# Query heads that leave transposed, a mixture routed between them, and a shared part cut in two

## The chip, the cores and the metric

One core of one Trainium2 chip runs the kernel. The metric is device time in microseconds (us), the median of several executions of one program that holds the whole computation.

## The reference

A small audio tower: three residual parts over T = 3000 tokens (8 sequences of 375) of width 512. What the kernel must compute, cut to its core:

```
h = _ln(shared(nx) + sum_over_top2(expert(nx)), post_g, post_b)   # token mixture: nx = LN(x), 640 wide
q, k, v = LN(h) @ Wq.T + bq, ...          # 16 query heads, 4 key/value heads of 128
sq, sk  = elu(q) + 1, elu(k) + 1
kv      = einsum('bhsd,bhse->bhde', sk, v)
attn    = einsum('bhsd,bhde->bhse', sq, kv) / (sq . sum_s(sk) + 1e-6)
h       = h + attn @ Wo.T
xf      = LN(h)                                                    # last mixture
probs   = softmax(xf @ gate_w.T)          # 8 experts, the 2 best, weights rescaled to sum 1
out     = sum over the 2 best of weight * swiglu_expert(xf)        # hidden 352
sh      = silu(xf @ shw_gate) * (xf @ shw_up) @ shw_down           # hidden 704, all tokens
h       = h + out + sigmoid(xf @ shgate_w) * sh
```

All of it is float32. A matrix product is done as three products of rounded float32 parts (`three`, L74 to 78): hi by hi, hi by lo, lo by hi. So each operand has to be split into a hi (ScalarE, a copy into the rounded type) and a lo (VectorE, the subtraction).

## The kernel before, in words

The program is a row of stages. Each stage is a block of its own with its own semaphores, and all engines meet between two of them. Within a stage each engine runs a list of instructions in a fixed order, written by hand; a wait on a semaphore holds up all that stands behind it on that engine. A sequence is three tiles of 125 tokens; transposed it has 376 columns (one of them padding, `BN`).

- **Token routing** (`tok_route_phase`, L866): LayerNorm of x, transposes, the shared part of the token mixture, router logits, choice of the experts (two sequences at a time, `choose`, `find_slots`), and the expert weights of the token mixture, split as they arrive (`split_w`). On ScalarE `split_w(b + 1)` stands ahead of `root(b + 2)`, the softmax Exp and `keep(b)`; on VectorE `choose(b // 2)` stands ahead of `normalise(b + 2)`; on TensorE `ranks` stands ahead of `shared_half(b, 0)`.
- **Token experts** (`tok_expert_phase`, L1397) and **join** (`join_phase`, L1647): the token mixture's experts; then its combination, the second LayerNorm, keys, values and the sums of the attention. These are left as they are, but for `unit_tables` (L1360), which the first of them calls.
- **Query stage** (`query_phase`, L2091): 128 heads, 16 for each sequence, in a loop of 32 that is written out (the first 32 heads stand ahead of the loop). For head n TensorE does 12 matmuls for the queries (weights held, 376 columns of x), then for head n-1 `attend`: 9 matmuls with the query tokens held and 130 columns of k'v moving, the sum of the keys as one extra column, so the result has tokens in its rows and the norm in a column. Then three transposes for head n-2 and 9 matmuls of 512 columns with Wo for head n-3. ScalarE: Relu (L2299), Exp (L2301), the hi copy of q (L2305), the hi copy of the transposed result (L2311). VectorE: min, sum, q_lo, the norm plus 1e-6, its reciprocal over 125x3 (L2348), the product, a_lo, and after 16 heads the addition onto h (L2361). The weights arrive in 16 pieces of 1024 columns in a ring of two buffers, four of them before the first head and 12 in the first 12 heads; each is split by ScalarE (L2289) and VectorE (L2321).
- **Last mixture, shared part** (`moe_phase`, L93, called with tag "ffn"): for each sequence LayerNorm, transposes, split, router logits, choice, slots, scatter of the token ids into the experts' lists (GpSimd, L387), and beside it the shared SwiGLU in 6 chunks of the hidden width. The result of all tokens stays in SBUF (`rt_base`, 24 tiles of 125x512).
- **Experts** (`expert_phase`, L2368): tables of which expert each unit of 256 slots belongs to (VectorE), then 31 units: gather, three matrix products, store of y.
- **Combine** (`combine_phase`, L2758): for 24 tiles GpSimd gathers the two rows of y of each token (ring of four), VectorE adds them with their weights onto `rt_base` (L2785), ScalarE's queue stores them.

Of the kernel before, what the change touches and what calls it, by code (L numbers as in the profile page):

```python
# [14 lines left out]
ALU = mybir.AluOpType  # L15
# [11 lines left out]
B = 8  # L27
# [8 lines left out]
BN = 376  # L36

# [53 lines left out]


def moe_phase(nc, x_src, w1_cols, w2_rows, hidden_sizes, router, router_b, ln_g, ln_b, post_g, post_b, ident_dram,  # L93
              dst, tag, routes=None, xn_d=None, upper_dram=None, ids_d=None):

    tok = ln_g is not None
    HS = hidden_sizes
    NC = len(HS)
    K = x_src.shape[1]
    KT = K // P
    NR = router.shape[1]
    EPS_IN = 1e-6 if tok else 1e-5
    NB = 2 if K > 512 else 1
    NW = NC if tok else 1  # L120
    N = BT * TP


    ROUTER, LOGITS, SOFTMAX, EXP, TOP_A, TOP_B = KT, KT + 1, KT + 1, KT + 2, KT + 3, KT + 4
    STATS, ROOT, NORM = range(NC - 5, NC - 2) if tok else (0, 0, NC - 3), NC - 2, NC - 1
    RANKS = TOP_B + 1

    POST_STATS, POST_ROOT, POST = 1, 2, range(3, 3 + BT)

    with Semaphores(nc) as sems, ExitStack() as ctx:  # L130
        def sb(name, shape, dt=F32):
            return ctx.enter_context(nc.sbuf_tensor(f"{tag}_{name}", shape, dt))

        def sem(name):
            return sems.new(f"{tag}_{name}")

        w1_hi = sb("w1_hi", [P, NC, KT, 2, P], F32R)
        w1_lo = sb("w1_lo", [P, NC, KT, 2, P], F32R)
        w2_hi = sb("w2_hi", [P, NC, D], F32R)
        w2_lo = sb("w2_lo", [P, NC, D], F32R)  # L140
        if not tok:
            upper = sb("upper", [TP, TP])
            ones = sb("ones", [TP, TP])
            hots = sb("hots", [TP, 2, BT, E])
            both = sb("both", [TP, BT, E])
            pos = sb("pos", [TP, BT, E])
            prod = sb("prod", [TP, BT, E])
            slot_f = sb("slot_f", [TP, BT])
            slots = sb("slots", [TP, 2, 2, BT], I32)
            tid_f = sb("tid_f", [TP, BT])  # L150
            tids = sb("tids", [TP, 2, BT], I32)
            zero_i = sb("zero_i", [P, SLOTS // P], I32)
            small = sb("small", [1, 2])
        RING = 2 if tok else 4
        raw = sb("raw", [P, RING, KT * P])
        x_hi = sb("x_hi", [P, 2, KT, BN], F32R)
        x_lo = sb("x_lo", [P, 2, KT, BN], F32R)
        xn = sb("xn", [TP, 2, BT, K])
        acc = sb("acc", [TP, 2, BT, D]) if tok else routes["base"]
        sil = sb("sil", [P, 2, BN])  # L160
        hid = sb("hid", [P, 2, BN])
        h_hi = sb("h_hi", [P, 2, BN], F32R)
        h_lo = sb("h_lo", [P, 2, BN], F32R)
        ident = sb("ident", [P, P])
        r_raw = sb("r_raw", [P, KT, NR])
        r_hi = sb("r_hi", [P, KT, NR], F32R)
        r_lo = sb("r_lo", [P, KT, NR], F32R)
        st = sb("st", [TP, BT, NB, 6])
        mv = sb("mv", [TP, BT, 2])
        ve = sb("ve", [TP, BT])  # L170
        rs = sb("rs", [TP, BT])
        tmp = sb("tmp", [TP, BT])
        fence = sb("fence", [1, 4])
        lg = sb("lg", [TP, BT, NR])
        pr = sb("pr", [TP, BT, E])
        key = sb("key", [TP, BT, E])
        one = sb("one", [TP, BT, E])
        red = sb("red", [TP, BT])
        tops = [sb("top1", [TP, BT]), sb("top2", [TP, BT])]
        comb = sb("comb", [TP, 2, BT, NW])  # L180
        iota = sb("iota", [TP, E])
        xf = sb("xf", [P if tok else NR, N])
        rT = xf[0:NR, :]
        if tok:
            gb = sb("gb", [P, 2, KT])
            post = sb("post", [TP, 2, D])
            rb = sb("rb", [TP, E])
            post_st = sb("post_st", [TP, BT, 6])
            post_mv = sb("post_mv", [TP, BT, 2])
            post_ve = sb("post_ve", [TP, BT])  # L190
            post_rs = sb("post_rs", [TP, BT])
            post_tmp = sb("post_tmp", [TP, BT])
        gu = ctx.enter_context(nc.psum_tensor(f"{tag}_gu", [P, 2, 2, 512], F32))
        dn = ctx.enter_context(nc.psum_tensor(f"{tag}_dn", [P, BT, 512], F32))
        tp = ctx.enter_context(nc.psum_tensor(f"{tag}_tp", [P, 512], F32))
        rt = tp[0:NR, 0:BN]
        lt = tp[0:TP, BN:BN + BT * NR]


        const_in = sem("const_in")  # L200
        x_in = [sem("x_in0"), sem("x_in1")]
        acc_in = [sem("acc_in0"), sem("acc_in1")]
        w_in = [sem(f"w_in{i}") for i in range(RING)]
        stored = [sem("stored0"), sem("stored1")]
        xn_out = [sem("xn_out0"), sem("xn_out1")]
        pads = sem("pads")
        iota_done = sem("iota_done")
        bn_done = sem("bn_done")
        aggr_done = sem("aggr_done")
        var_done = sem("var_done")  # L210
        sqrt_done = sem("sqrt_done")
        xn_done = sem("xn_done")
        tr_full = sem("tr_full")
        xf_done = sem("xf_done")
        xhi_done = sem("xhi_done")
        xlo_done = sem("xlo_done")
        rhi_done = sem("rhi_done")
        rlo_done = sem("rlo_done")
        rt_full = sem("rt_full")
        rt_done = sem("rt_done")  # L220
        lg_full = sem("lg_full")
        lg_done = sem("lg_done")
        mx_done = sem("mx_done")
        ex_done = sem("ex_done")
        gate_done = sem("gate_done")
        whi_done = sem("whi_done")
        wlo_done = sem("wlo_done")
        gu_full = sem("gu_full")
        sil_done = sem("sil_done")
        h_done = sem("h_done")  # L230
        hhi_done = sem("hhi_done")
        hlo_done = sem("hlo_done")
        dn_full = sem("dn_full")
        acc_done = sem("acc_done")
        post_bn = sem("post_bn")
        post_aggr = sem("post_aggr")
        post_var = sem("post_var")
        post_sqrt = sem("post_sqrt")
        post_done = sem("post_done")
        norm_chain = sem("norm_chain")  # L240
        top_chain = sem("top_chain")
        post_chain = sem("post_chain")
        setup_chain = sem("setup_chain")
        tables = sem("tables")
        both_done = sem("both_done")
        sums_full = sem("sums_full")
        sums_read = sem("sums_read")
        slots_done = sem("slots_done")
        slot_chain = sem("slot_chain")
        ids_zero = sem("ids_zero")  # L250
        ids_out = [sem("ids_out0"), sem("ids_out1")]
        summed = sem("summed")

        def at_time(b, par, c, time, ahead, least=None):


            out = []
            for late in range(2):
                u = b + (ahead - late)
                if time == c + late * NC and not (isinstance(u, int) and not (ahead if least is None else least) <= u < B):  # L260
                    out.append((u, (par + ahead - late) % 2))
            return out

        def sequences(eng, body):

            body(0, 0)
            body(1, 1)
            with eng.Fori(2, B - 3, 2) as i:
                for par in range(2):
                    body(i + par, par)  # L270
            body(B - 2, 0)
            body(B - 1, 1)

        def parity(par, c):

            return (par * NC + c) % 2

        def rank_of(z):

            return gu[0:TP, z, 1, BN:BN + BT * E]  # L280

        def total_of(z):
            return gu[0:TP, z, 1, BN + BT * E:BN + 2 * BT * E]

        def pieces(c):

            h, out = HS[c], []
            for p in range(3 * c, 3 * c + 3):
                buf, half = raw[:, p % RING, :], p % 3
                if half < 2:  # L290
                    out.append((p, buf.rearrange("p (k n) -> p k n", n=P)[:, :, 0:h], w1_hi[:, c, :, half, 0:h],
                                w1_lo[:, c, :, half, 0:h]))
                else:
                    out.append((p, buf[0:h, 0:D], w2_hi[0:h, c, :], w2_lo[0:h, c, :]))
            return out

# [7 lines left out]
        def _(sp):  # L304
            sp.dma_start(xn[:, 0], rows(x_src, 0)).then_inc(x_in[0], 16)

            def weights(c):
                for p, to, _, _ in pieces(c):
                    if p >= RING:
                        sp.wait_ge(wlo_done, p - RING + 1)  # L310
# [2580 lines left out]
```

## Time and profile before

| what | value |
|---|---|
| median of three runs | 2558.52 us (2557.83 to 2560.08) |
| the profiled execution | 2564.34 us, its span 2562.6 |
| TensorE (PE) matmul busy | 2012.4 us, 79% |
| weight loads (PEld), beside it | 1787.0 us, 70% |
| VectorE (DVE) | 1411.3 us, 55% |
| ScalarE (ACT) | 1004.3 us, 39% |
| GpSimd (POOL) | 403.0 us, 16% |

The busy share of TensorE in 40 equal slices of the span (a digit is tenths, 9 is 90% or more), and under it its granted clock in the same slices (tenths of full speed):

```
PE   4654499439994999999999955777779499999940
PEclk9766699769997999999999986888889699999975
```

How to read it: the span is divided over six stages, so a share of the span is a mean over parts with different limits. The query stage is the run of nines in the slices 12 to 23, the shared part of the last mixture the sevens behind it, the experts the second run of nines, and the combine stage the last slice and a half. PE is time with a matmul in the array, also at the lower clock.

### The profile page before, as it was taken

Reading aid. Unit: us, or ns where it says so; the run is one execution under the profiler, and the core shown is the slowest. Engines: PE = TensorE matmul, PEld = TensorE weight load, DVE = VectorE, ACT = ScalarE, POOL = GpSimd, SP = SyncE. Lnnn points to the kernel's source line nnn. Section 1 sums busy time; section 2 is a strip of 40 time slices with the busy share of each in tenths; the row PEclk is TensorE's granted clock in tenths of the full one; section 3 lists DMA queues with packets and bytes.
Section 4 is the critical chain, followed back from the end, with each engine's and each line's share of the span. In section 5 each row is a group of like instructions: output and inputs, shape, how many; then the busy total and the mean of one; then the engine's idle time right before and its main releaser. Section 6 shows DMA issues by size and latency. Waiting matters only on the chain. (4 is left out here: it accounts for less than half of the span.)

```text
span 2562.6 us, 36207 instructions
## 1 busy us (share of the span) xinstructions
PE 2012.4 (79%) x11992; PEld 1787.0 (70%) x11992; DVE 1411.3 (55%) x3164; ACT 1004.3 (39%) x1866; POOL 403.0 (16%) x462
## 2 busy tenths in 40 slices
PE   4654499439994999999999955777779499999940
PEld 3543399326774999999999944666668399999940
DVE  4543255368853655555555535555556466666633
ACT  3543366234543433333333313222222166666620
POOL 0223433222100000000000000111111222212135
PEclk9766699769997999999999986888889699999975
DMA  4443366545524211011101014111110367777736
GB/s 145 128 116 85 83 186 182 144 140 164 193 86 146 92 57 58 8 51 58 57 2 57 13 45 135 37 37 37 37 39 11 126 215 239 246 230 234 236 120 202
DMA packets 148875, 286.55 MB, mean 112 GB/s; under 512 B 39838, under 2 KB 51390, under 8 KB 148732
## 3 DMA queue, kind: packets, MB, share of 16 engines
q1 hardware_dynamic: 96948, 188.51, 22.0%
q0 software_dynamic: 40096, 65.54, 9.9%
q10 hardware_dynamic: 11688, 30.65, 3.6%
q8 instruction: 83, 1.36, 0.2%
q14 instruction: 60, 0.49, 0.1%
HBM read 198.66 MB, written 85.76 MB: 111 GB/s over the span
## 5 line engine op out<-in xcount | busy, mean ns | idle before, releaser
L76 PE MATMUL ex_gu<-ex_x_hi,ex_w_hi 128*128 128x256 f32 x744 | 210.8, 283 | 3.8 <-issue 3.8
L78 PE MATMUL ex_gu<-ex_x_hi,ex_w_lo 128*128 128x256 f32 x744 | 210.9, 283 | 0.0
L77 PE MATMUL ex_gu<-ex_x_lo,ex_w_hi 128*128 128x256 f32 x744 | 210.1, 282 | 0.0
L76 PE MATMUL q_qp<-q_x_hi,q_wq_hi 128*128 128x376 f32 x512 | 172.3, 336 | 32.1 <-DVE q_wq_lo L2321 30.2
L2299 ACT ACTIVATE q_rel<-q_qp,q_bias 128x376 f32<-128x376 f32 x128 | 73.6, 575 | 264.6 <-PE q_qp L78 264.6
L78 PE MATMUL q_qp<-q_x_hi,q_wq_lo 128*128 128x376 f32 x512 | 172.6, 337 | 0.0
L77 PE MATMUL q_qp<-q_x_lo,q_wq_hi 128*128 128x376 f32 x512 | 172.3, 337 | 0.0
L76 PE MATMUL q_wp<-q_wo_hi,q_a_hi 128*125 128x512 f32 x384 | 161.2, 420 | 0.1
L2333 DVE TENSOR_SCALAR q_ex<-q_qp,q_bias 128x376 f32<-128x376 f32 x128 | 77.8, 608 | 138.5 <-ACT q_rel L2299 137.9
L78 PE MATMUL q_wp<-q_wo_hi,q_a_lo 128*125 128x512 f32 x384 | 151.7, 395 | 0.0
L77 PE MATMUL q_wp<-q_wo_lo,q_a_hi 128*125 128x512 f32 x384 | 151.6, 395 | 0.0
L76 PE MATMUL ffn_gu<-ffn_x_hi,ffn_w_hi 128*128 128x376 f32 (+1 forms) x384 | 137.5, 358 | 4.1 <-DVE rt_next L704 4.1
L76 PEld LDWEIGHTS ex_gu<-ex_x_hi,ex_w_hi 128*128 128x128 f32 x744 | 135.4, 182 | 5.8 <-issue 4.4
L2224 POOL DMA_DIRECT2D h<-q_res x8 | 10.3, 1292 | 819.9 <-DVE q_res L2361 819.9
L77 PEld LDWEIGHTS ex_gu<-ex_x_lo,ex_w_hi 128*128 128x128 f32 x744 | 135.5, 182 | 1.2
L78 PEld LDWEIGHTS ex_gu<-ex_x_hi,ex_w_lo 128*128 128x128 f32 x744 | 135.5, 182 | 0.0
L77 PE MATMUL ffn_gu<-ffn_x_lo,ffn_w_hi 128*128 128x376 f32 (+1 forms) x384 | 132.9, 346 | 0.0
L78 PE MATMUL ffn_gu<-ffn_x_hi,ffn_w_lo 128*128 128x376 f32 (+1 forms) x384 | 132.4, 345 | 0.0
L76 PEld LDWEIGHTS q_qp<-q_x_hi,q_wq_hi 128*128 128x128 f32 x512 | 97.3, 190 | 38.7 <-issue 33.0
L2621 DVE TENSOR_TENSOR ex_w_lo<-ex_w_raw,ex_w_hi 128x704 fp32r<-128x704 f32 x124 | 110.1, 890 | 17.2 <-ACT ex_w_hi L2618 16.5
L2336 DVE TENSOR_TENSOR q_rel<-q_rel,q_ex 128x376 f32<-128x376 f32 x128 | 70.5, 550 | 74.9 <-ACT q_ex L2301 74.9
L2338 DVE TENSOR_TENSOR q_q_lo<-q_rel,q_q_hi 128x376 fp32r<-128x376 f32 x128 | 70.5, 551 | 74.8 <-ACT q_q_hi L2305 74.8
(387 smaller groups left out, 5971.3 us busy)
## 6 DMA issues: line engine op xcount, KB each, us to landing
ex_w_raw<-ffn_w SPq DMA_DIRECT2D x31, 1408.0 KB
ex_w_raw<-ffn_w SPq DMA_DIRECT2D x31, 512.0 KB
y<-ex_y ACTq DMA_DIRECT2D x31, 512.0 KB
tok_y<-te_y SPq DMA_DIRECT2D x27, 512.0 KB
tr_xn<-x SPq DMA_DIRECT2D x8, 937.5 KB
tok_xn<-tr_xn SPq DMA_DIRECT2D x8, 937.5 KB
xT_hi<-kv_x_hi SPq DMA_DIRECT2D x8, 752.0 KB, 6.1
xT_lo<-kv_x_lo SPq DMA_DIRECT2D x8, 752.0 KB, 12.7
```

What stands on the lines that cost most here:

```text
L76: eng.matmul(out, w_hi, x_hi, start=first, stop=False)
L77: eng.matmul(out, w_hi, x_lo, start=False, stop=False)
L78: return eng.matmul(out, w_lo, x_hi, start=False, stop=last)
L2224: pool.dma_start(rows(dst, b + par), res[:, par]).then_inc(stored[par], 16)
L2299: nc.scalar.activation(rel[:, z, :], qp[:, z, 0:BN], ACT.Relu, bias=bias[:, h:h + 1]).then_inc(rel_done, 1)
L2333: nc.vector.tensor_scalar(ex[:, z, :], qp[:, z, 0:BN], bias[:, h:h + 1], 0.0, ALU.add, ALU.min).then_inc(mn_done, 1)
L2336: nc.vector.tensor_tensor(rel[:, z, :], rel[:, z, :], ex[:, z, :], ALU.add).then_inc(sq_done, 1)
L2338: nc.vector.tensor_tensor(q_lo[:, z, :], rel[:, z, :], q_hi[:, z, :].bitcast(F32), ALU.subtract).then_inc(qlo_done, 1)
L2621: nc.vector.tensor_tensor(lo, raw, hi.bitcast(F32), ALU.subtract).then_inc(w1lo_done, 1)
```

## The change

- `tok_route_phase`: three calls change places (below). `unit_tables` is cut into three functions (`units_of_counts`, `unit_places`, `token_rows`) that do the same in the same order.
- `query_phase` becomes `attend_phase`, written out for all 128 heads. The attend step is turned round: k'v (128 columns), and the sum of the keys repeated in 128 columns, are held, and 376 columns of q move. So a head leaves with its channels in its rows, and the norm stands in all 128 rows: no transposes, but a reciprocal over 128x376. There is one pair of PSUM banks for the two results. Relu and Exp are computed as exp(-relu(-q-b)), and the sum of two by one instruction with add and max. The ring of weights has three buffers.
- The routing of the last mixture is done in the same stage: after sequence s has ended, its addition, LayerNorm, transposes (of 128 columns, at steps 6, 8, 10, 12), logits (one step later), softmax, choice, ranks and slots are issued between the heads of the next sequence, at the steps below. Its transposed splits, its LayerNorm and h are stored to HBM.
- `moe_phase`'s shared part becomes `shared_phase`, called twice: "fa" for the sequences 0 and 1 ahead of the experts (its result is added onto h in HBM; the unit tables of the experts are made there), "fb" for the other six behind the experts. The last 64 hidden columns of gate and of up are merged into one pass of 128. In "fb" GpSimd gathers rows of y in a ring of four tiles, and VectorE adds them to the sequence once its shared part is complete; `combine_phase` goes.

The core of the diff:

```diff
@@ tok_route_phase
-                if b % 2 == 0 and b:
-                    ranks(b // 2 - 1)
...
                 shared_half(b, 0)
+                if b % 2 == 0 and b:
+                    ranks(b // 2 - 1)
...
-                split_w(b + 1)
                 if b + 2 < B:
                     root(b + 2)
...
                 keep(b)
+                split_w(b + 1)
...
+                if b + 2 < B:
+                    normalise(b + 2)
                 if b % 2:
                     choose(b // 2)
-                if b + 2 < B:
-                    normalise(b + 2)
@@ attend_phase
+    ADD, STATS, ROOT, NORM, TURN, CHOOSE, RANK, SLOT = 2, 3, 3, 5, 6, 14, 16, 17
+    STEPS = NHEADS + SLOT + 1
...
+            def attend(n):                      # TensorE: waits for q_lo of head n and at of head n - 1
...
+            for n in range(STEPS):
+                if n < NHEADS:
+                    queries(n)
+                if 1 <= n <= NHEADS:
+                    attend(n - 1)
+                for k in range(KT):
+                    if ended(n, TURN + 2 * k) is not None:
+                        transposes(ended(n, TURN + 2 * k), k)
+                    if ended(n, TURN + 2 * k + 1) is not None:
+                        logits(ended(n, TURN + 2 * k + 1), k)
+                if ended(n, RANK) is not None:
+                    ranks(ended(n, RANK))
+                if 3 <= n < NHEADS + 3:
+                    project(n - 3)
...
+            for n in range(STEPS):              # ScalarE
+                if n < NHEADS:
+                    power(n)
+                if 1 <= n <= NHEADS:
+                    norms(n - 1)
+                if n < NHEADS:
+                    split_q(n)
...                                             # split_f(s, k)
+                if 1 <= n <= NHEADS:
+                    split_a(n - 1)
+                if ended(n, ROOT) is not None:
+                    root(ended(n, ROOT))
+                if ended(n, CHOOSE) is not None:
+                    softmax(ended(n, CHOOSE))
+                if n < len(LATER):
+                    split(len(START) + n)
...
+            def invert(n):                      # VectorE
+                dve.wait_ge(nrm_done, n + 1)
+                v.reciprocal(nrm[:], nrm[:]).then_inc(rec_done, 1)
...
+                if n < NHEADS:
+                    features(n)
+                if 1 <= n <= NHEADS:
+                    invert(n - 1)
+                if n < NHEADS:
+                    split_q(n)
+                if 1 <= n <= NHEADS:
+                    weigh(n - 1)
...                                             # split_f, gather_logits
+                if 1 <= n <= NHEADS:
+                    split_a(n - 1)
+                if ended(n, ADD) is not None:
+                    finish(ended(n, ADD))
...                                             # statistics, normalise, softmax, choose, find_slots
+                if n < len(LATER):
+                    split(len(START) + n)
@@ shared_phase
+            for m in range(NS):                 # TensorE
+                for c in range(CH):
+                    gate_up(m, c)
+                    if m or c:
+                        down(*divmod(m * CH + c - 1, CH))
...
+                v.tensor_tensor(h_lo[ps, n % 2, :], hid[ps, n % 2, :], h_hi[ps, n % 2, :].bitcast(F32),
+                                ALU.subtract).then_inc(hlo_done, 1)
+                if m and c == 1:
+                    keep(m - 1)
+                if join and m and c >= 3:
+                    for o in ended(m - 1)[c - 3:c - 2]:
+                        combine(o)
@@ build
-    query_phase(...)
-        moe_phase(...)
-        expert_phase(nc, xn, ffn_w1, ffn_w2, routes, ident, ids, y)
-        combine_phase(nc, y, routes, out)
+        attend_phase(...)
+        shared_phase(nc, fT_hi, fT_lo, ffn_sh1, ffn_sh2, h2, EARLY, routes, "fa")
+        expert_phase(nc, xn, ffn_w1, ffn_w2, routes, ident, ids, y)
+        shared_phase(nc, fT_hi, fT_lo, ffn_sh1, ffn_sh2, h2, [u for u in range(B) if u not in EARLY], routes, "fb", y,
+                     out)
```

`keep` multiplies the three tiles of down's result with the gate and adds h (one VectorE instruction each); `down(m, 0)` waits for it, since there is one set of PSUM banks. `ended(n, j)` is the sequence whose last head lies j steps back.

## Rows read from the trace of the kernel before

**Rows 1.** Windows, by stage: window, length, busy PE, PEld, DVE, ACT, POOL, clock, DMA, GB/s.

```profile
0.00:775.80 775.80, 525.14 (x2898) 433.05 (x2898) 420.52 (x941) 341.31 (x595) 181.73 (x210) 0.83 0.46 138
775.80:1524.00 748.20, 702.23 (x4224) 644.84 (x4224) 412.28 (x936) 269.62 (x528) 10.34 (x8) 0.97 0.15 51
1524.00:2014.00 490.00, 359.93 (x1832) 308.77 (x1832) 262.74 (x747) 126.15 (x216) 63.16 (x69) 0.86 0.18 48
2014.00:2468.80 454.80, 425.13 (x3038) 400.32 (x3038) 279.78 (x492) 267.19 (x527) 86.43 (x128) 0.97 0.67 219
2468.80:2562.60 93.80, 0.00 (x0) 0.00 (x0) 36.00 (x48) 0.00 (x0) 61.34 (x48) 0.50 0.65 197
```

**Rows 2.** Timeline, PE, one head: start, duration, instruction, out<-in, shape.

```profile
1484.05 0.33 PE L76 MATMUL q_qp<-q_x_hi,q_wq_hi 128*128 128x376 f32 x1
...
1486.11 0.23 PE L76 MATMUL q_op<-q_kv_hi,q_q_hi 128*125 128x130 f32 x1
...
1487.05 0.51 PE L2265 MATMUL q_tp<-q_ident,q_at 125*128 125x125 f32 x3
1487.31 0.48 PE L76 MATMUL q_wp<-q_wo_hi,q_a_hi 128*125 128x512 f32 x1
...
1489.48 0.33 PE L76 MATMUL q_qp<-q_x_hi,q_wq_hi 128*128 128x376 f32 x1
```

**Rows 3.** Timeline, token routing (in brackets the idle time before, and who ended it).

```profile
134.60 1.27 ACT L1165 ACTIVATE tk_w_hi<-tr_raw 128x1280 fp32r<-128x1280 f32 x1 [10.04 <-DMA tr_raw<-tok_w]
...
208.78 1.51 PE L1064 MATMUL tr_tp<-tr_ident,tr_xn 125*128 125x125 f32 x6 [21.94 <-DVE tr_xn L1252]
```

**Rows 4.** Lines, query stage: count | busy us, mean ns | idle before, releaser.

```profile
L2299 ACT ACTIVATE q_rel<-q_qp,q_bias 128x376 f32<-128x376 f32 x128 | 73.6, 575 | 264.6 <-PE q_qp L78 264.6
...
L2321 DVE TENSOR_TENSOR q_wo_lo<-q_raw,q_wo_hi 128x1024 fp32r<-128x1024 f32 x8 | 9.7, 1216 | 0.4 <-ACT q_wo_hi L2289 0.4
```

**Rows 5.** Timeline, ACT and DVE, one head of the query stage.

```profile
1482.13 0.52 ACT L2301 ACTIVATE q_ex<-q_ex 128x376 f32<-128x376 f32 x1 [0.68 <-DVE q_ex L2333]
1482.68 0.55 DVE L2336 TENSOR_TENSOR q_rel<-q_rel,q_ex 128x376 f32<-128x376 f32 x1 [0.58 <-ACT q_ex L2301]
...
1483.81 0.55 DVE L2338 TENSOR_TENSOR q_q_lo<-q_rel,q_q_hi 128x376 fp32r<-128x376 f32 x1 [0.58 <-ACT q_q_hi L2305]
1484.28 0.15 DVE L2347 TENSOR_SCALAR q_rn<-q_op 125x3 f32<-125x3 f32 x1
```

**Rows 6.** Single lines, reciprocals: count, least/mean/most ns, first and last start; shapes.

```profile
L86 DVE RECIPROCAL kv_rs<-kv_rs x16: 156/167/176, 530.7 to 725.1; 125x3 f32<-125x3 f32 x16
...
L2348 DVE RECIPROCAL q_rn<-q_rn x128: 175/176/179, 813.4 to 1503.1; 125x3 f32<-125x3 f32 x128
...
L1303 DVE RECIPROCAL tr_red<-tr_red x4: 191/191/192, 84.4 to 245.5; 125x6 f32<-125x6 f32 x4
```

**Rows 7.** LayerNorm and choice: timeline rows, and a row of lines.

```profile
1549.58 1.87 DVE L602 BATCH_NORM_STATS2 ffn_st<-ffn_xn 125x6 f32<-125x512 f32 x3
...
698.34 1.28 ACT L1909 ACT_TABLE_LOAD   x1
...
L658 DVE TENSOR_REDUCE ffn_red<-ffn_key 125x3 f32<-125x24 f32 x16 | 2.8, 178 | 0.6
```

**Rows 8.** Windows, a gap on PE among the experts, and the time behind it.

```profile
2049.40:2051.90 2.50, 0.23 (x2) 0.26 (x3) 2.04 (x4) 2.50 (x6) 0.18 (x1) 0.98 0.27 92
2051.90:2055.30 3.40, 3.40 (x18) 3.40 (x18) 1.47 (x3) 0.39 (x1) 2.66 (x3) 0.51 0.34 87
```

**Rows 9.** Timeline, ends of the query stage, of the shared part, of the experts' tables.

```profile
1509.81 1.89 DVE L2361 TENSOR_TENSOR q_res<-q_wp,q_res 125x512 f32<-125x512 f32 x3 [3.10 <-PE q_wp L78]
...
2002.83 1.18 POOL L387 DMA_INDIRECT ids<-ffn_tids,ffn_slots  x1 [0.30 <-issue]
...
2020.84 0.41 SPq L2479 DMA_DIRECT2D ex_w_raw<-ffn_w  x1
```

**Rows 10.** Windows, the start of the query stage.

```profile
776.00:801.00 25.00, 0.00 (x0) 0.00 (x0) 4.84 (x4) 4.23 (x4) 0.00 (x0) 0.50 0.65 201
```

More of the change, by code:

```diff
@@ L1357, in _, with units_of_counts @@
             v.tensor_copy(routes["count"][:], rank[:, 0:E])
-def unit_tables(link, v, dve, count, thr, uiota, unit, maxc, nu, region, tiles, slot_f, row, table_done):
+def units_of_counts(link, v, count, thr, uiota, maxc, nu, tiles):
     over, units, uinc, uge, uexp, ublk, shift, starts, in_region, rowf, uexp_i, ublk_i = tiles
@@ L1373, in unit_tables, with unit_places @@
                          uiota[:].unsqueeze(2).broadcast_to((TP, nu, E)), ALU.is_le))
+def unit_places(link, v, dve, uiota, maxc, nu, tiles, table_done):
+    over, units, uinc, uge, uexp, ublk, shift, starts, in_region, rowf, uexp_i, ublk_i = tiles
+    last = uinc[:, 0]
     link(v.tensor_reduce(uexp[:], uge[:], AX.X, ALU.add))
@@ L1384, in unit_tables, with token_rows @@
     v.tensor_copy(ublk_i[:], ublk[:]).then_inc(table_done, 1)
+def token_rows(link, v, unit, tiles, slot_f, row):
+    over, units, uinc, uge, uexp, ublk, shift, starts, in_region, rowf, uexp_i, ublk_i = tiles
     link(v.scalar_tensor_tensor(out=shift[:], in0=units[:], scalar=-float(unit), in1=starts[:], op0=ALU.mult,
@@ new lines, in attend_phase @@
+        pr = sb("pr", [TP, BT, E])
+        key = sb("key", [TP, BT, E])
+        hots = sb("hots", [TP, 2, BT, E])
+        both = sb("both", [TP, BT, E])
+        pos = sb("pos", [TP, BT, E])
+        prod = sb("prod", [TP, 2, BT, E])
+        red = sb("red", [TP, BT])
+        tops = [sb("top1", [TP, BT]), sb("top2", [TP, BT])]
+        slots = sb("slots", [TP, 2, NT], I32)
+        tids = sb("tids", [TP, NT], I32)
+        zero_i = sb("zero_i", [P, SLOTS // P], I32)
+        small = sb("small", [1, 2])
@@ L2139, in query_phase @@
+        ids_out = sem("ids_out")
+        tables = sem("tables")
+        signs = sem("signs")
         whi_done = sem("whi_done")
@@ L2281, in _, with queries @@
-            steps(pe, body)
+            def queries(n):
+                b, h, z = n // NH, n % NH, n % 2
+                if h == 0:
+                    pe.wait_ge(b_in[b % 2], 64 * (b // 2 + 1))
+                if n >= 2:
+                    pe.wait_ge(sq_done, n - 1)
+                if b == 0 and h % QH == 0:
+                    pe.wait_ge(wlo_done, PIECES.index(("q", h // QH, KT - 1)) + 1)
+                hd = slice(h * HD, (h + 1) * HD)
+                for k in range(KT):
+                    mm = three(pe, qp[:, z, 0:BN], wq_hi[:, k, hd], wq_lo[:, k, hd], x_hi[:, b % 2, k, :],
+                               x_lo[:, b % 2, k, :], k == 0, k == KT - 1)
+                mm.then_inc(q_full, 1)
@@ new lines, in project @@
+            def project(n):
+                b, h, z = n // NH, n % NH, n % 2
+                pe.wait_ge(alo_done, n + 1)
+                if b == 0 and h % OH == 0:
+                    pe.wait_ge(wlo_done, PIECES.index(("o", h // OH)) + 1)
+                if h == 0 and b:
+                    pe.wait_ge(res_done, b * BT)
+                for i in range(BT):
+                    tk = slice(i * TP, (i + 1) * TP)
+                    mm = three(pe, wp[0:TP, i, :], a_hi[:, z, tk], a_lo[:, z, tk], wo_hi[:, h, :], wo_lo[:, h, :],
+                               h == 0, h == NH - 1)
+                mm.then_inc(wo_full, 1)
@@ new lines, in logits, with ranks @@
+            def logits(s, k):
+                pe.wait_ge(flo_done, s * KT + k + 1)
+                for t in range(BT):
+                    tk = slice(t * TP, (t + 1) * TP)
+                    mm = three(pe, lt[:, t * NRP:(t + 1) * NRP], f_hi[:, k % 2, tk], f_lo[:, k % 2, tk], r_hi[:, k, :],
+                               r_lo[:, k, :], True, True)
+                mm.then_inc(lt_full, 1)
+            def ranks(s):
+                pe.wait_ge(both_done, s + 1)
+                pe.matmul(rank, upper[:], both[:].rearrange("p t e -> p (t e)"), start=True, stop=False)
+                pe.matmul(rank, ones[:], cum[:, s * BT:(s + 1) * BT, :].rearrange("p t e -> p (t e)"), start=False,
+                          stop=True).then_inc(rank_full, 1)
@@ L2314, in _ @@
-            steps(act, body)
+            act.wait_ge(ids_zero, 32)
+            a.activation(r_hi[:], r_raw[:], ACT.Copy).then_inc(rhi_done, 1)
+            act.wait_ge(signs, 2)
+            for n in range(STEPS):
[5 more added lines that the diff above has]
+                    split_q(n)
+                for k in range(KT):
+                    if ended(n, TURN + 2 * k) is not None:
+                        split_f(ended(n, TURN + 2 * k), k)
+                if 1 <= n <= NHEADS:
[6 more added lines that the diff above has]
+                    split(len(START) + n)
@@ new lines, in statistics @@
+            def statistics(s):
+                for t in range(BT):
+                    dve.wait_ge(res_done, s * BT + t + 1)
+                    v.bn_stats(st[:, t, :], res[:, s % 2, t, :]).then_inc(stats, 1)
+                for t in range(BT):
+                    dve.wait_ge(stats, s * 2 * BT + BT + t)
+                    v.bn_aggr(mv[:, t, :], st[:, t, :]).then_inc(stats, 1)
+                dve.wait_ge(stats, (s + 1) * 2 * BT)
+                v.tensor_scalar(ve[:], mv[:, :, 1], 1e-5, None, ALU.add).then_inc(var_done, 1)
@@ L2709, in _ @@
         def _(dve):
-            v = nc.vector
-            link = Link(dve, chain)
-            dve.wait_ge(tables, 4)
-            link(v.tensor_tensor(count[:], routes["next"][:], starts[:], ALU.subtract))
-            link(v.tensor_tensor(over[:], count[:].unsqueeze(2).broadcast_to((TP, E, MAXC)),
-                                 thr[:].unsqueeze(1).broadcast_to((TP, E, MAXC)), ALU.is_gt))
-            link(v.tensor_reduce(units[:], over[:], AX.X, ALU.add))
-            usrc, step, uz = units[:], 1, 0
```

1537 lines of the change are left out of this document (608 added, 929 removed).

## The prediction, made blind

> **What bounds the kernel now.** I read the page's share of busy time and its strips, then the windows by stage, then one head of the query stage on each engine, then the waits at the edges of the stages. The windows [rows 1] show what bounds each stage. In the query stage (775.8 to 1524.0) TensorE is busy 702 of 748 us and VectorE 412: TensorE bounds it. In the last mixture's shared part (1524 to 2014) it is busy 360 of 490, so 130 us are lost there to routing waits, to the start and to the tail. In the combine stage it does nothing for 93.8 us, and GpSimd, which issues the gathers, is busy 61. The change goes for these last two: 584 us in which TensorE has 360 us of work.
>
> One head of the query stage [rows 2]: queries 1484.05 to 1486.11 = 2.06 us for 12 matmuls of 376 columns (0.172 each), attend to 1487.05 (0.94), transposes to 1487.31 (0.26), project to 1489.48 (2.17 for 9 matmuls of 512, 0.241 each); period 5.43. ScalarE and VectorE follow with slack.
>
> **The change part by part.** All against the profiled execution: span 2562.6, with 1.7 us around it 2564.3; the median of the runs is 5.8 below that, so I take my difference off 2558.5.
>
> *1. Token routing (first stage), reordered.* At three odd sequences TensorE waits for xn, at most 21.94 us [rows 3]. VectorE does the choice, with its wait for ScalarE's Exp, ahead of the normalisation; ScalarE stands ahead of the Exp in a weight split that waits for its DMA (10.04 us at 134.60, [rows 3]). The change puts Exp and normalisation ahead of both. Three such waits are at most 66 us; transfers and the split itself remain (the next expert needs those weights), so I take a third: **-20**. Bounds: -35 if the DMA is not late next, +5 if it is and keep() only shifts.
>
> *2. Attend stage, the head itself.* TensorE: 12 x 0.172 + 6 attend matmuls of 376 columns (1.03) + 2.17 = 5.26, no transposes: 0.17 less per head, x128 = -22. But VectorE and ScalarE now carry a chain that loops: one pair of op banks, so attend(n) waits for at(n-1); and at(n) depends on Relu, Exp, features, reciprocal, split and product that stand in order. Prices: Relu 0.575 [rows 4], Exp and copies 0.52, two-operand VectorE work 0.55 at 376 columns; from one engine to the other 0.03 (Exp ends 2.65, the addition starts 2.68); a VectorE instruction that waits for nothing new starts 0.08 before the one ahead of it ends (split ends 1484.36, next 1484.28) [rows 5]. The new one is the **reciprocal over 128x376** in place of 125x3. The trace has it at 3 columns, 176 ns, and at 6, 191 ns [rows 6]: 5 ns a column, which leaves 161 fixed, so 0.161 + 376 x 5 = **2.04, I take R = 2.1**. Low end: as a plain two-operand pass, 0.55. High end: the other row at 3 columns has mean 167; 167 to 191 is 8 ns a column, R = 3.15. I take the pair with the narrow spreads (175/176/179 and 191/191/192). The loop from at to at: split 0.52, Relu 0.575, Exp 0.52, features 0.60, R, split 0.55, product 0.54, three handoffs of 0.03 less four overlaps of about 0.08: 3.06 + R = 5.2. TensorE's 5.26 just wins: -22 stands, with almost no slack left in either. At R = 0.55 the head is TensorE's anyway and nothing is gained; at 3.15 it is rival B.
>
> The Trainium skill, "VectorE: DVE Perf Modes", section "First, the fixed hardware budget", says that the reciprocal runs as an iterative divide with a repeat count of 8. If each count were one cycle of the 0.96 GHz that its section "Specifications" gives, that would be by estimate 8.3 ns a column and R 3.3: rival B's side. The narrow rows, at 5 ns a column [rows 6], speak against it; the mean of 167 does not.
>
> *3. Routing folded into the attend stage.* The work (LayerNorm, 4 x transposes, splits and logits, softmax, two choices, slots) is no longer a stage, but it is issued in order in the same VectorE and ScalarE queues, at the end of a step, ahead of the next head's Relu and features. A step with X of it on VectorE has an interval of about 2.5 + R + X = 4.65 + X (the four other passes of the head, 0.54 to 0.60 each, their handoffs, and the reciprocal; the ScalarE work of the next head runs beside X), so it adds X less 0.6. From the rows [rows 7]: final addition 1.9 for three tiles (q_res), statistics 1.87 + 0.8 with aggregation, a small reduction 0.18 + 0.03 to the next. So per sequence: addition +1.3; statistics 2.7 with the root and the reload of the Exp table (1.28) that stands before the next Exp, +4.7; normalisation 2.5, +1.9, and transposes that wait for it, +0.5; choice 1.3 and 2.7, +0.6 and +2.1; slots 1.25, +0.6; TensorE's own transposes, logits and ranks, 4 x (0.27 + 0.98) + 0.4 = 5.4 (logits: nine small matmuls, like the old attend's nine in 0.94). The sum is 17.1; about 1.1 of slack is used again in the steps after: 16 a sequence, x7 = **+112** (the eighth falls in the tail). Low end: only TensorE's 5.4, +38. High end +150, when each delay is paid on both engines.
>
> Also: the first 12 steps carry a weight piece each, 1.22 on VectorE [rows 4] and a copy of as many columns on ScalarE: 0.9 a step over the slack, **+10** (0 if TensorE still waits for the weights themselves then, as now; 25 if both engines' pieces add up). TensorE idles 2 to 5 us at most of these places, and after 2.5 us of idleness its granted clock was 0.51 for the next 3.4 us [rows 8], 1.2 of 2.4 GHz, so 1.7 us of work lost: for one such gap a sequence **+10** (bounds 0 and +50, for four a sequence). The tail: the last sequence's routing after the last head has nothing beside it: addition and statistics 4.6, root and normalisation 2.8, four rounds at 4.4 (transposes 0.3, two splits 1.1, logits 1, gathering 0.3, and the steps' waits), choice and slots 6.9, then the scatter of ids. The last id scatter before issued at 2002.83 and the stage ended at 2014.0 [rows 9, 1]: 11 us. With six scatters of 1.2 ahead of that: 51 to 55, against 14 now (last addition 1509.81 to 1524.0): **+40**. Attend stage: -22 + 112 + 10 + 10 + 40 = **+150**, 898 us.
>
> *4. Shared part, in two halves.* Per sequence: 11 half-chunks x 12 x 0.172 = 22.7 and 6 x 9 down matmuls at 0.241 = 13.0: 35.7 [rows 2]. Between two sequences down(m,0) waits for keep(m-1), which stands on VectorE behind the next chunk's split: 3 a time. Start: before the first matmul of the query stage 25 us passed with nothing on TensorE [rows 10], and here the weight splits follow: 32, later 36. Early half: 32 + 2 x 35.7 + 3 + 3 (unit tables on VectorE) + 14.6 to the end of the stores = 124. Late half: 36 + 6 x 35.7 + 5 x 3 + 6 (gathers late) + 16 (keep, product, store) = 287. The gathers are hidden: 6 a sequence at 1.3 (combine window: 48 in 61.34) are 7.7 of 38 us; the VectorE additions, 0.75 each, too. Sum 411 in place of 490.0 + 93.8: **-173**. If the gathers are not hidden, +30 to +60 (rival E).
>
> *5. Expert stage* without its tables: its first weight transfer was issued at 2020.84 [rows 9], 6.8 after the stage began: **-7**.
>
> Sum: -20 + 150 - 173 - 7 = **-50**: about **2508 us**.
>
> **The rivals.**
> B, slower: the reciprocal is dear. At R = 3.15 the loop is 6.21 and VectorE sets the pace of all 128 heads: 0.95 x 128 = +122 over the forecast; TensorE's routing work (5.4 a sequence) and some of its stalls then fit beside, about -28. +95: 2603. It decides against the change from R = 2.8 on (loop 5.87: 0.61 x 128 = 78, less 28). For it: the mean of 167, and no row at hundreds of columns. Against: the narrow rows.
> C, the routing hides wholly: TensorE loses only 5.4 a sequence: 112 becomes 38: 2434. For it: VectorE is busy only 412 of the query stage's 748 us [rows 1]. Against: what is in order ahead of features delays them, and the loop has 0.06 of slack.
> D, no overlaps and more slow clock: the loop is 3.38 + R = 5.5, 0.25 x 128 = +32, and three more slow spells a sequence, 3 x 1.7 x 7 = +36, partly the same time: 2555, no change.
> E, the combine is not hidden in the late half: the first gathers wait for nothing but the start, but keep, product and store of a sequence stand in one VectorE queue with the chunks: +30 to +60, 2540 to 2565. Against: VectorE's load there is some 26 of 38 us.
>
> **How the numbers follow.** Forecast 0.50 (its own range 2450 to 2560, from -20's bounds, the +38 to +150 of the routing and the clock), B 0.22, C 0.08, D 0.14, E 0.06. 0.2% is 5 us, about what the spread of the runs (2557.8 to 2560.1) can tell from none. Faster: 0.48 of the forecast's, all of C, half of D and a bit of E and B: 0.68; same 0.06; slower 0.26. For 8 in 10 the range takes in B's centre and C's: 2440 to 2615.
>
> **What would show it.** Reciprocal of 128x376 in the profile after: near 2.1 (above 2.8: B). Between two heads without routing 5.26 on TensorE. Steps 2 to 6, 13 to 17 after a sequence longer by the X above; the gaps named "DVE at" or "DVE q_lo". A tail of about 50 us without heads. The stages after: 756, 898, 124, 448, 287. It is wrong if the head's period isn't near 5.3 or if the late half takes above 310.

## The result and the profile after

The changed kernel takes 2651.55 us (median of 4 runs, 2649.13 to 2654.42) against 2558.47 for the kernel before: ratio 1.0363, interval 1.0345 to 1.0381. It is slower by 3.6%; the forecast was 2% faster, and the time lies above the range.

The changed kernel by stage, in the columns of [rows 1]: token routing to join, attend, early half, experts, late half.

```profile
0.00:759.00 759.00, 531.76 (x2898) 433.58 (x2898) 419.84 (x941) 340.63 (x595) 179.09 (x211) 0.84 0.47 141
759.00:1689.40 930.40, 771.27 (x3874) 687.64 (x3874) 691.47 (x1090) 376.33 (x723) 60.76 (x69) 0.91 0.22 61
1689.40:1793.90 104.50, 75.31 (x372) 68.09 (x372) 33.74 (x69) 23.65 (x41) 0.39 (x4) 0.86 0.29 101
1793.90:2242.20 448.30, 424.75 (x3038) 400.63 (x3038) 273.09 (x465) 267.80 (x527) 86.11 (x125) 0.97 0.67 223
2242.20:2647.50 405.30, 230.68 (x1116) 207.88 (x1116) 95.97 (x152) 47.67 (x89) 60.04 (x48) 0.79 0.33 95
```

Set against the forecast's stages (756, 898, 124, 448, 287): 759, 930, 104, 448, 405. Three hold within 20 us; the attend stage is 32 over, the late half **118 over**. Of its 405 us TensorE works 231, and the waits of TensorE in that half say for what it stood (in us: total, times, longest):

```profile
PE fb_gu L77 <- DMA fb_x_lo<-fT_lo: 136.9, 5, 61.2
PE fb_dn L77 <- DVE fb_base L2160: 15.2, 5, 3.0
PE fb_dn L77 <- DVE fb_h_lo L2196: 12.6, 2, 12.4
```

It waited for x, an ordinary load of a tensor that was finished in the attend stage. SyncE's queue there, between two sequences and at the place of the longest wait (start, duration, issue):

```profile
2407.88 0.29 SPq L2011 DMA_DIRECT2D out<-fb_base  x1
2418.96 0.27 SPq L2007 DMA_DIRECT2D fb_base<-h  x1
2419.28 0.57 SPq L2001 DMA_DIRECT2D fb_x_hi<-fT_hi  x1
...
2469.36 0.29 SPq L2011 DMA_DIRECT2D out<-fb_base  x1
2481.21 0.27 SPq L2007 DMA_DIRECT2D fb_base<-h  x1
2482.05 0.27 SPq L2011 DMA_DIRECT2D out<-fb_base  x1
2506.69 0.25 SPq L2007 DMA_DIRECT2D fb_base<-h  x1
2506.99 0.57 SPq L2011 DMA_DIRECT2D out<-fb_base  x1
2521.36 0.25 SPq L2007 DMA_DIRECT2D fb_base<-h  x1
2521.66 0.56 SPq L2001 DMA_DIRECT2D fb_x_hi<-fT_hi  x1
```

Each store of a finished sequence (L2011) first waits for VectorE's sum. It is followed by the load of a base into the same buffer (L2007), which waits until the store has landed, 11 to 25 us; only behind it stands the load of x (L2001), for the sequence that TensorE needs next. Before sequence five there are three such pairs in a row. The waits of SyncE's queue in that half, and TensorE's wait before the last sequence, ahead of whose x stands a store but no load of a base:

```profile
SPq L2011 <- DVE fb_base L2177: 273.6, 7, 61.9
SPq L2007 <- DMA out<-fb_base: 72.7, 5, 24.4
...
2588.93 0.68 PE L77 MATMUL fb_gu<-fb_x_hi,fb_w_hi 128*128 128x376 f32 x1 [11.44 <-DMA fb_x_lo<-fT_lo]
```

So the order costs TensorE in two ways: with the wait for the sum alone x is still 11 us late, and the landings add up to 73. The chain of waits says the same:

```profile
2482.05 24.62 DMA out<-fb_base
2506.99 14.36 DMA out<-fb_base
2521.66 0.56 SPq L2001
2522.26 14.09 DMA fb_x_lo<-fT_lo
2536.39 0.68 PE fb_gu L77
```

In the attend stage the reciprocal (in the page's list of costliest groups the first) and what it does to a head:

```profile
L1770 DVE RECIPROCAL q_nrm<-q_nrm 128x376 f32<-128x376 f32 x128 | 319.1, 2493 | 5.0 <-ACT q_nrm L1688 4.8
```

R is 2.493 us, not 2.1. The plain heads (no routing, no weight piece) follow each other at 5.475, so the loop is 2.98 + R, as the forecast had it (3.06 + R). It is longer than TensorE's own head (5.26 in the forecast, 5.17 in experiment 2): VectorE and ScalarE set the pace of the plain heads and of those with routing or a weight piece on VectorE. They don't set that of the eight heads a sequence in which TensorE does transposes or logits beside its head: there it has no gap (a window in the columns of [rows 1]):

```profile
1038.00:1072.00 34.00, 34.00 (x194) 31.38 (x193) 27.65 (x35) 16.09 (x33) 0.00 (x0) 1.00 0.13 43
```

These heads take 6.15 and 5.50 in turn, here and in experiments 2, 4, 5 and 7 alike. VectorE around the step with the statistics, and the one after, in which TensorE also waits:

```profile
1001.52 2.49 DVE L1770 RECIPROCAL q_nrm<-q_nrm 128x376 f32<-128x376 f32 x1
...
1006.23 1.87 DVE L1793 BATCH_NORM_STATS2 q_st<-q_room 125x6 f32<-125x512 f32 x3
1008.14 0.62 DVE L1796 BATCH_NORM_AGGREGATE q_mv<-q_st 125x2 f32<-125x6 f32 x3
...
1011.52 0.61 DVE L1760 SCALAR_TENSOR_TENSOR q_sq<-q_qp,q_more,q_ex 128x376 f32<-128x376 f32 x1 [2.57 <-ACT q_ex L1682]
1012.05 2.49 DVE L1770 RECIPROCAL q_nrm<-q_nrm 128x376 f32<-128x376 f32 x1
...
1018.41 2.50 DVE L1770 RECIPROCAL q_nrm<-q_nrm 128x376 f32<-128x376 f32 x1 [0.81 <-ACT q_nrm L1688]
```

From one reciprocal to the next are 10.53 us, then 6.36. The 2.57 us for which VectorE waits for Exp are ScalarE's root (0.20), Relu (0.56), the reload of the table (1.28) and Exp itself (0.52).

### The profile page after: what moved, and what is told of

The parts are those of the page before. It is cut to its first block and busy times, and to the rows that moved or that the text cites. A ratio compares the mean times of both kernels' runs of the same rounds, so it can differ in the third digit from the quotient of the medians.

```text
span 2647.5 us, 33282 instructions
## 1 busy us (share of the span) xinstructions
PE 2033.8 (77%) x11298; PEld 1797.8 (68%) x11298; DVE 1514.1 (57%) x2717; ACT 1056.1 (40%) x1975; POOL 386.4 (15%) x455
## 5 line engine op out<-in xcount | busy, mean ns | idle before, releaser
L1770 DVE RECIPROCAL q_nrm<-q_nrm 128x376 f32<-128x376 f32 x128 | 319.1, 2493 | 5.0 <-ACT q_nrm L1688 4.8
L1700 ACT ACTIVATE q_a_hi<-q_at 128x376 fp32r<-128x376 f32 x128 | 66.3, 518 | 349.4 <-DVE q_at L1776 321.5
L77 PE MATMUL fb_gu<-fb_x_hi,fb_w_hi 128*128 128x376 f32 x264 | 94.5, 358 | 137.2 <-DMA fb_x_lo<-fT_lo 136.9
L78 PE MATMUL q_wp<-q_wo_lo,q_a_hi 128*125 128x512 f32 x384 | 160.4, 418 | 0.0
L79 PE MATMUL q_wp<-q_wo_hi,q_a_lo 128*125 128x512 f32 x384 | 159.8, 416 | 0.0
L2188 DVE TENSOR_TENSOR fb_hid<-fb_sil,fb_gu 128x376 f32<-128x376 f32 (+1 forms) x36 | 19.7, 546 | 237.1 <-ACT fb_sil L2124 237.1
L77 PEld LDWEIGHTS fb_gu<-fb_x_hi,fb_w_hi 128*128 128x128 f32 x264 | 53.5, 203 | 143.1 <-DMA fb_x_lo<-fT_lo 139.2
L77 PE MATMUL q_op<-q_q_hi,q_kv_hi 128*128 128x376 f32 x256 | 91.7, 358 | 59.4 <-DVE q_at L1776 57.4
L1760 DVE SCALAR_TENSOR_TENSOR q_sq<-q_qp,q_more,q_ex 128x376 f32<-128x376 f32 x128 | 77.8, 607 | 93.6 <-ACT q_ex L1682 92.9
L2124 ACT ACTIVATE fb_sil<-fb_gu 128x376 f32<-128x376 f32 (+1 forms) x36 | 17.4, 483 | 285.2 <-PE fb_gu L79 285.2
```

Of the source, the lines that this page charges most:

```text
L77: eng.matmul(out, w_hi, x_hi, start=first, stop=False)
L78: eng.matmul(out, w_hi, x_lo, start=False, stop=False)
L79: return eng.matmul(out, w_lo, x_hi, start=False, stop=last)
L1700: a.activation(a_hi[:, n % 2, :], at[:], ACT.Copy).then_inc(ahi_done, 1)
L1760: v.scalar_tensor_tensor(out=sq[:], in0=qp[:, z, 0:BN], scalar=more[:, h:h + 1], in1=ex[:, z, :], op0=ALU.add, op1=ALU.max).then_inc(sq_do ...
L1770: v.reciprocal(nrm[:], nrm[:]).then_inc(rec_done, 1)
```

## The experiments

All are timed against the kernel before on the chip of their series, where that took 2561 to 2563 us; differences are taken between ratios (the changed kernel's is 1.0363; 0.001 is 2.6 us).

**1. x ahead of the stores.**

```diff
             for m in range(1, NS + 1):
+                if m + 1 < NS:
+                    load_x(m + 1)
                 for o in ended(m - 1):
                     store(o)
...
-                if m + 1 < NS:
-                    load_x(m + 1)
```

> The changed kernel with one thing turned round: in the shared part, SyncE's queue issues the loads of the next sequence's x ahead of the stores of the sequence before, and not behind them. Theory (queue order): in the late half TensorE waits 137 us for x, of which 18 are the start; the other four waits (26, 20, 61, 11) go, some 10 to 20 come back as waits for gathers where three sequences are combined in a row. Late half 405 down to 290 to 305, total 2651 down to 2535 to 2550, below the kernel before. Rival (gathers or the bandwidth of the transfers set the late half): the x arrives no earlier or the wait turns to the gathered rows, total 2620 or more.

Measured 2561.58, ratio 1.0004 (0.9993 to 1.0015): 92 us less than the change, and as fast as before. TensorE's waits in the late half:

```profile
PE fb_gu L77 <- DMA fb_x_lo<-fT_lo: 38.5, 2, 22.8
PE fb_dn L77 <- DVE fb_h_lo L2196: 17.5, 3, 12.3
PE fb_dn L77 <- DVE fb_base L2160: 17.2, 5, 5.0
```

The first wait, 22.8 us at the start of the half, is the same as in the change (22.7; the expectation had 18 for it and 26 for the next, which was 21.4); the other four, 114.3 us there, are one of 15.7 here. Queue order is shown as the cause; the late half, 317 us, and the total miss their ranges by 12 us. The wait that is left is where three sums stand in a row: the x of the sequence after is still behind their stores.

**2. Half of the reciprocal.**

```diff
-                v.reciprocal(nrm[:], nrm[:]).then_inc(rec_done, 1)
+                v.reciprocal(nrm[:, 0:BN // 2], nrm[:, 0:BN // 2]).then_inc(rec_done, 1)
```

> The changed kernel with the reciprocal over 188 of the 376 columns; the other columns are weighted with the norm itself, so the numbers behind it differ. Theory (the chain through VectorE sets the head): the reciprocal falls from 2.49 to about 1.33, heads without routing from 5.47 to TensorE's 5.26, heads with routing or a weight piece by up to 1.16 each; attend stage about 28 us less from the plain heads and 40 to 60 in all, total 2590 to 2612. Rival (TensorE sets the head, the chain has slack): heads stay at 5.47, total within 5 us of 2651.

Measured 2590.81, ratio 1.0123 (1.0101 to 1.0144): 61 less. The instruction (least/median/most ns), and two that follow each other in plain heads:

```profile
L1770 DVE RECIPROCAL q_nrm<-q_nrm x128: 1314/1318/1328, 786.6 to 1559.3; 128x188 f32<-128x188 f32 x128
...
865.47 1.32 DVE L1770 RECIPROCAL q_nrm<-q_nrm 128x188 f32<-128x188 f32 x1
870.64 1.32 DVE L1770 RECIPROCAL q_nrm<-q_nrm 128x188 f32<-128x188 f32 x1
```

The attend stage went from 930 to 868 us (759.9 to 1628.4). VectorE's part sets the pace, and a microsecond of R costs about 52 us, not 128: a plain head can only fall from 5.475 to TensorE's 5.17, and the eight with transposes or logits don't fall. Part of the gain was lost again: five times the normalisation waited for the store of h from the same buffer, 20.1 us in all, which in the change it did once, in the tail. Whether the chain or VectorE's load is what costs, this run can't tell; experiments 4 and 5 can.

**3. The token routing's order alone**, the three moves of the diff shown above, made in the kernel before.

> The kernel before with the token routing's three reorderings alone. Theory (they act alone, and are all of the first stages' 17 us): 2558 down by 15 to 19, to 2540 to 2543. Rival (part of the 17 us comes from elsewhere): less than 10.

Measured 2549.92, ratio 0.9951 (0.9934 to 0.9967): 8 to 17 less, between theory and rival. The next stage starts 13.2 us earlier; in the change it was 16.8, and in the ten runs built on the change, whose first stages are the same, 13.6 to 17.6. So the moves give most of it by themselves, and what the rest of the change adds is within the spread of such traces. Why less than the 48 us by which the wait for xn fell (from 96.2 in all): TensorE's waits in the first 300 us of this kernel show that a part came back as a wait for ScalarE, which was 0.6 before:

```profile
PE tr_tp L1064 <- DVE tr_xn L1252: 48.2, 8, 20.4
...
PE tr_tp L1064 <- ACT tr_xf L1156: 22.8, 6, 16.9
```

**4. The loop opened.** The numerator is copied out of its bank, two buffers for norms and numerators, engines a head further apart:

```diff
-    ADD, STATS, ROOT, NORM, TURN, CHOOSE, RANK, SLOT = 2, 3, 3, 5, 6, 14, 16, 17
+    ADD, STATS, ROOT, NORM, TURN, CHOOSE, RANK, SLOT = 3, 4, 5, 6, 8, 16, 19, 21
...
-                    pe.wait_ge(at_done, n)                 # attend
+                    pe.wait_ge(num_done, n)
...
+                a.activation(num[:, n % 2, :], op[:, 0, 0:BN], ACT.Copy).then_inc(num_done, 1)
...
-                if n < NHEADS:                             # ScalarE; VectorE alike
-                    power(n)
-                if 1 <= n <= NHEADS:
-                    norms(n - 1)
-                if n < NHEADS:
-                    split_q(n)
+                if 1 <= n <= NHEADS:
+                    split_q(n - 1)
+                if n < NHEADS:
+                    power(n)
+                if 2 <= n <= NHEADS + 1:
+                    norms(n - 2)
...
-                    split_a(n - 1)
+                    split_a(n - 3)
```

> The changed kernel with the loop of the attend stage opened: ScalarE copies the numerator out of the bank too, so that attend no longer waits for the product; norms and numerators have two buffers each; each engine works one head further behind (attend on head n-2, project on n-4), hi of q is taken a step later, and routing steps move by 1 to 4. Nothing of the work is left out, one copy of 0.55 a head is added on ScalarE. Theory (what costs is the order of a loop, not VectorE's load of about 4.5 a head and 15.6 a sequence): heads at TensorE's 5.26, a sequence at 90 to 94 in place of 106, attend stage 930 down to 800 to 840, total 2525 to 2565. Rival (VectorE's load, or the reciprocal's length by itself, sets the pace): a sequence at 100 or more, total 2600 or more.

Measured 2563.32, ratio 1.0007 (0.9997 to 1.0018): 91 less. It is the effect of the whole edit, buffers, copy and moved steps together. The attend stage is 842 us, a sequence 94.6 (from reciprocal to reciprocal over sixteen heads), both just past the theory's upper end. TensorE is busy 645 of 680 us between 860 and 1540, and waits there for VectorE alone:

```profile
PE q_wp L77 <- DVE q_a_lo L1777: 34.3, 36, 2.4
```

**5. The open loop with half of the reciprocal**, to see whether VectorE still counts:

```diff
-                v.reciprocal(nrm[:, n % 2, :], nrm[:, n % 2, :]).then_inc(rec_done, 1)
+                v.reciprocal(nrm[:, n % 2, 0:188], nrm[:, n % 2, 0:188]).then_inc(rec_done, 1)
```

> The kernel with the opened loop (x still behind the stores) and the reciprocal over 188 columns, 1.32 in place of 2.49; the other columns are weighted with the norm itself. Theory (with the loop open TensorE sets the pace and VectorE's 1.2 us a head are spare): 2563 less 0 to 20, where the closed loop gave 61. Rival (VectorE's load still sets it): 45 or more less.

Measured 2510.97, ratio 0.981 (0.9791 to 0.9829): 50 less than the open loop. The rival is right: a sequence falls from 94.6 to 88.9, which is TensorE's own work (16 x 5.17 and some 6 for the routing's matmuls). So the closed loop cost 11.4 us a sequence, and VectorE's load 5.7 more, in the steps with routing; neither alone.

**6. Both repairs.**

> The changed kernel with both repairs at once: x loaded ahead of the stores, and the attend stage's loop opened. Theory (two separate losses in two stages): the two differences add, 2651 - 90 - 88 = 2473, 2465 to 2481. Rival (one cause, as a clock or a transfer that both runs shared): less than 150 in all, 2500 or more.

Measured 2471.83, ratio 0.965 (0.963 to 0.967). From 1.0363 the two differences of 0.0359 and 0.0356 lead to 0.9648: they add.

**7. The forecast's sizes.** The first repair and a reciprocal of 313 columns.

> The changed kernel with both terms that the prediction had wrong set to its values: x loaded ahead of the stores, and the reciprocal over 313 columns (143 + 313 x 6.25 ns = 2.10 us, the R of the forecast); the other 63 columns are weighted with the norm itself, so the numbers behind it differ. Theory (these two sizes are the whole error, the rest of the sum held): heads at 5.26 without routing, 2561 less 30 to 45: 2515 to 2532, near the forecast's 2508. Rival (other terms of the sum were wrong too and cancelled): outside 2500 to 2540.

Measured 2521.91, ratio 0.9847 (0.983 to 0.9863). With R at the forecast's value and the x ahead of the stores, the kernel is 14 us from the forecast: these two are the bulk of the error. That it comes so near is in part luck. By stage the attend stage takes 888 us for 898, the early half 105 for 124 and the late half still 317 for 287; the three nearly cancel.

**8 to 11. A faster kernel.** Four steps, each on top of the one before, from both repairs on; the first makes two changes at once.

```diff
# 8: loads of x by ScalarE's queue, behind the last split of the sequence; early sequences combined one at a time
+                m = n // CH + 2
+                if c == CH - 1 and m < NS:
+                    act.dma_start(x_hi[:, m % 2].bitcast(F32), fT_hi_d[seqs[m]]).then_inc(x_in[m % 2], 16)
+                    act.dma_start(x_lo[:, m % 2].bitcast(F32), fT_lo_d[seqs[m]]).then_inc(x_in[m % 2], 16)
...
+    ORDER = [seqs[0], seqs[1], rest[0], seqs[2], rest[1]] + list(seqs[3:]) if join else list(seqs)
# 9: keep behind chunk 0
-                if m and c == 1:
+                if m and c == 0:
                     keep(m - 1)
# 10: gathers behind the weights
+                pool.wait_ge(wlo_done, NW)
# 11: ring
-    R = 4
+    R = 6
```

> The kernel with both repairs, and in the shared part's halves the loads of x go by ScalarE's queue, right behind the last split that uses the buffer; the two sequences of the early half are combined one at a time, beside the second and third sequence, not both beside one. Theory (three stores in a row, 24 and 14 us each with the load of base that waits for them, still held one x back by 23 us, and their gathers VectorE by some 10): 20 to 38 less than the two repairs, 2435 to 2455. Rival (the 23 us are the transfer of x itself, against gathers and stores): less than 10.

> As the one with the spread, and keep(m-1) stands on VectorE behind chunk 0 of the next sequence in place of chunk 1. Theory: down(m,0) waited 3 to 5 us a sequence for it (17 in the late half, 3 in the early one); the additions now end while TensorE still does gate and up of chunk 1: 14 to 20 less. Rival (VectorE then waits in order for down's last result, and holds up chunk 1's product): no change, or up to 5 more.

> As the one with keep moved, and the gathers of the late half start only when the first weights are split. Theory (the first eight gathers share the transfers with the weights: weight pieces took 12 and 24 us, and TensorE stood 18 and 12): 8 to 16 less. Rival (the weights' own amount sets their time, or the gathers then come late for the first sum): within 4, or slower.

> The best kernel so far (both repairs, spread, keep moved, gathers late) with a ring of six tiles for the gathered rows in the late half, not four. Theory (VectorE waits some 9 to 10 us for gathered rows where two sequences are combined beside one, and TensorE stands for half of it): 2417 less 8 to 14. Rival (the gathers are bound by GpSimd, 1.5 us each, and by the release of tiles, whatever the ring): within 4.

Measured, in this order: 2457.35, ratio 0.9596 (0.9577 to 0.9615), 14 less; 2431.29, 0.9494 (0.9476 to 0.9511), 26 less; 2416.65, 0.9435 (0.9419 to 0.9451), 15 less; **2410.6, 0.9406 (0.9384 to 0.9427)**, 7 less, which the intervals can't quite tell from none. The first fell short: the wait for x went (39.4 to 23.3 us, the start alone), but TensorE's waits for h_lo, ahead of which VectorE waits for gathered rows (14.0 us for 7.4), rose from 17.4 to 22.6. The second gave more than the 16 us of waits that it took away: by the two traces 19 in the late half, 3 in the early one and 3 in stages that the edit doesn't touch. The third is in its range, the last just under its own (8 to 14). The waits of the late half in the last one:

```profile
PE fb_gu L77 <- DMA fb_x_lo<-fT_lo: 18.3, 1, 18.3
PE fb_dn L77 <- DVE fb_base L2159: 9.5, 1, 9.5
PE fb_dn L77 <- DVE fb_h_lo L2195: 1.7, 2, 1.5
```

With step 10 the late half takes 264 us and the attend stage 842. So the change, with its queue, its loop and these steps repaired, ends 5.9% below the kernel before; step 11 is that kernel.

## Why the prediction was wrong, by its steps

**The step that failed is the late half of part 4**: "36 + 6 x 35.7 + 5 x 3 + 6 (gathers late) + 16". It followed TensorE, VectorE and GpSimd, and not SyncE's queue, in which the loads of x stand behind the stores. There a wait for a sum, and ahead of all but the last also one for a store's landing, holds up the x of every sequence from the third on. The term missing is 114 us of waits for x (136.9 less 22.7 at the start); taking the order away left 16 of them and gave back 92. Two other terms nearly cancel: the first matmul came 18 us after the start, not 36, and the 6 x 35.7 = 214 us of matmuls took 231, at a granted clock of 0.79 over the stage. Rival E named a late combination at the same place, but by the gathers and VectorE, with half of the price, and the runs show neither: with x there in time (the first of the steps 8 to 11) the gathers cost some 10 us, the waits for the split (22.6) less the 12.1 at the start.

**The reciprocal was mis-sized**: 2.49 for 2.1. Two instructions of 3 and 6 columns gave 5 ns a column [rows 6]; the change shows 2.493 at 376, and experiment 2 1.318 at 188: 6.25 ns a column and 143 fixed. The row of 3 columns at a mean of 167, which the forecast put aside, would have given 8. Where the forecast's two engines stood 0.06 apart, 0.39 more turned the winner: plain heads at 5.475 for 5.26. Few heads are plain, and in the later sequences none: most of the price is 0.39 in each routing step and weight piece on VectorE, and more in the step with the ranks (some 8.1, and 6.8 in experiment 7). Experiments 1 and 7, which differ in R alone, are 40 us apart. Rival B had the place and the form right, but it charged the difference to all 128 heads, less 28 us; eight of sixteen didn't pay it, and the R of 2.8 from which it decides was not reached. By the forecast's sum the reciprocal alone would have left the change some 10 us faster (2508 + 40); no run shows that, and experiment 1, with x earlier but not always in time, is as fast as before. The Trainium skill's count of 8 ("VectorE: DVE Perf Modes", section "First, the fixed hardware budget") gave 3.3 as an estimate; the measured 2.49 lies between that and the 2.04 of the two narrow rows.

**What held.** The loop: 2.98 + R against 3.06 + R. The price of each routing step over the loop, forecast and measured in the later sequences: addition 1.3 and 1.24, statistics with root and table 4.7 and 4.75 (a step of 10.22; the one shown is 10.53), normalisation 1.9 and 1.83, choice 0.6 and 0.74, 2.1 and 2.14, slots 0.6 and 0.73. TensorE's own transposes and logits added 3.5 over the longer loop for 5.4. Not forecast: 2.7 in the step with the ranks, where TensorE waits for the choice, and 0.9 in the step behind the statistics. A sequence costs 18.4 over sixteen plain heads (106.0 against 87.6) where 16 were forecast; over seven that is 17 us more. The weight pieces: 12 x 1.07 = 13 for 10. The tail is 63 us for 14 before, 49 more for 40: its normalisation waits 10.5 us for the store of the same buffer. The start, which the forecast left as it was, is 8 us shorter.

**Smaller ones.** Token routing 17 for 20; experiment 3, with the moves alone, is 12.5 faster. Early half 104 for 124: its first matmul came 14 us after the start, not 32. Experts 448 for 448.

Rival C (routing hides) was the wrong picture for this order of work; with the loop open it comes near (94.6 a sequence, and 88.9 with a light VectorE). Rival D's slower clock is there (0.91 over the attend stage, 0.97 in the query stage [rows 1]); what it costs is inside the step prices above and was not told apart.

## What to carry to other kernels

When a stage is rewritten, read each queue that only issues transfers as an engine with its own order: a load that is needed soon must not stand behind a wait for a sum or for a store's landing. A cost extrapolated from 3 to 376 columns is a range, and where two engines stand within 2% of each other the range decides who sets the pace. A loop over several engines in fixed order costs their sum; here more buffers and a head of distance brought a sequence from 106.0 us to 94.6, where TensorE's own work is 88.9.

## What the runs showed of the hardware

The reciprocal on VectorE takes 6.25 ns a column in float32 (1.318 us at 188 columns, 2.493 at 376), some six times the slope of the two-operand passes here (0.55 us at 376 columns, 1.22 at 1024 [rows 5, 4]). In the chain of the changed kernel a store of 750 KB landed in 12.5 us while GpSimd issued four more gathers of rows (2345.39), in 14.4 beside the load of a base of the same size, with no gather issued (2506.99), and in 24.6 beside such a load and eight gathers (2482.05); which of them it was that slowed it was not tested.
